# Turned maxima and turned output moved to the banks that ScalarE empties, the normalising moved to GpSimd

### Which function is being tuned?

```python
xn = _layernorm(x)                       # the attention normalises once more, with gain and bias
q = (xn @ Wq + bq).reshape(B, T, H, D // H)      # H = 16 heads of 16
k, v = ...                                       # alike
attn = jnp.einsum('bnhd,bmhd->bnmh', q, k) * scale
w = jax.nn.softmax(attn, axis=2)
y = jnp.einsum('bnmh,bmhd->bnhd', w, v).reshape(B, T, D)
# experts: top 2 of 8, softmax of their logits, plus 2 shared experts
x = x + y + ffn(xn)
```

### Which lines change?

The turned maxima and the turned output no longer use `ps_s` but `ps_t`. ScalarE copies the turned maxima with scale -1 into `shift` (before: VectorE), and copies the turned output into a new tile `o_raw` in SBUF. VectorE still takes the reciprocal of the sums, now from `o_raw`; the two multiplications go from VectorE to GpSimd, which reads `o_raw`. TensorE turns the maxima one step later in a group (step 1, before step 0) and the output one step later (step 5, before step 4); the preparation of q, k and v for a later batch lies in steps 3, 2 and 5 of their groups (before 4, 0 and 4). In each step this extra work stands ahead of the values' product (before: behind it). The wait of ScalarE on the reciprocal before it overwrites `oT` is gone, and new waits on `attn_done` guard `o_raw`.

```diff
@@ -151,6 +151,7 @@
         shift = sb("shift", [UNITS, 2, P], F32R)
         probs = sb("probs", [P, NB, GROUP, T], F32)
         oT = sb("oT", [P, T], F32)
+        o_raw = sb("o_raw", [P, T], F32)
         recip = sb("recip", [P, NB, GROUP, 2], F32)
         fence = sb("fence", [P, 1], F32)
         attn = sb("attn", [P, 2, NB, D], F32)
@@ -181,18 +182,19 @@
         pv_done = sem("pv_done")
         oT_ready = sem("oT_ready")
         recip_ready = sem("recip_ready")
+        attn_done = sem("attn_done")
 
         PARAM_DMAS = 2
         TOTAL = TOP_K + 3
         block = ctx.enter_context(nc.Block())
 
-        EXTRA = {(0, 6): "vt", (1, 4): "xa", (2, 4): "q", (3, 0): "k", (3, 4): "v"}
+        EXTRA = {(0, 1): "max", (0, 5): "out", (0, 6): "vt", (1, 1): "max", (1, 4): "xa", (2, 1): "max",
+                 (2, 3): "q", (2, 5): "out", (3, 1): "max", (3, 2): "k", (3, 5): "v"}
         LEAD_KINDS = ("xa", "q", "k", "v", "vt")
+        LEAD_MAX = len(LEAD_KINDS)
         LEAD_T = 2 * len(LEAD_KINDS) - 1
         PER_T = GROUPS * UNITS + len(EXTRA)
-        LEAD_S = 2 * UNITS + 1
-        PER_S = GROUPS * (UNITS + 1) + 2
-        assert LEAD_T % BANKS == 0 and PER_T % BANKS == 0 and 2 * PER_S % SLOTS_S == 0
+        assert LEAD_T % BANKS == 0 and PER_T % BANKS == 0 and UNITS % SLOTS_S == 0
 
         def fixed(v):
             return isinstance(v, int)
@@ -214,57 +216,51 @@
 
         def extra_at(b, g, s):
             kind = EXTRA.get((g, s))
-            if kind == "vt":
-                return kind if has_next(b) else None
-            return kind if kind and prepares(b) else None
+            there = {None: False, "vt": has_next(b), "max": not at_end(b, g), "out": not at_start(b, g)}
+            return kind if there.get(kind, prepares(b)) else None
+
+        def extras(b):
+            return sum(1 for at in EXTRA if extra_at(b, *at))
 
...
-            b = n - 1 if kind == "vt" else n - 2
-            (g, s), = [at for at, name in EXTRA.items() if name == kind]
-            off = t_off(b, g, 2 * s + 1) + 1
-            return t_base(b) + off, t_bank(b, off)
-
...
+            at, = [at for at, name in EXTRA.items() if name == kind]
+            return extra_unit(n - 1 if kind == "vt" else n - 2, *at)
+
+        def max_unit(b, g):
+            return extra_unit(b, g, 1)
+
+        def out_unit(b, g):
+            if fixed(b) and b == B:
+                at = t_base(B - 1) + GROUPS * UNITS + extras(B - 1)
+                return at, at % BANKS
+            return extra_unit(b, g, 5)
 
         def other_pair(k):
             return (k + 2) % GROUP
+
+        def s_use(b, g, k):
+            return (b * GROUPS + g + 2) * UNITS + k, k % SLOTS_S
 
         def batches(eng, body):
 
@@ -305,8 +301,8 @@
                     sp.dma_start(stack[:, g, :].bitcast(F32),
                                  terms[g * rows:(g + 1) * rows, par].bitcast(F32)).then_inc(stacks_loaded[g], 16)
 
-            def load_shift(g, par, freed):
-                sp.wait_ge(s_freed, freed)
+            def load_shift(g, par, unit):
+                sp.wait_ge(t_freed, unit + 1)
                 for j in range(GROUP):
                     row = j * ROWS + SHIFT_SLOT
                     sp.dma_start(q_stack[row:row + 1, g, :].bitcast(F32),
@@ -317,12 +313,12 @@
             sp.wait_ge(terms_set, 2)
             for g in range(GROUPS):
                 load_stacks(0, 0, g)
-            load_shift(0, 0, UNITS + 3)
+            load_shift(0, 0, LEAD_MAX)
 
             def body(b, par):
                 for g in range(GROUPS):
                     if not at_end(b, g):
-                        load_shift((g + 1) % GROUPS, (g + 1) % 2, s_use(b, par, "max", g)[0] + 1)
+                        load_shift((g + 1) % GROUPS, (g + 1) % 2, max_unit(b, g)[0])
                     if g == 1 and has_next(b):
                         load_base(b + 1, 1 - par)
                     if g == 2 and not at_start(b):
@@ -380,9 +376,23 @@
                 pool.wait_ge(total_step, step + (TOP_K + 1))
                 pool.tensor_tensor(total[:, par], total[:, par], base[:, par], ALU.add).then_inc(total_step, 1)
 
-                pool.wait_ge(s_freed, out_use(n + 1, 1 - par, 0)[0] + 1)
+                pool.wait_ge(attn_done, n * 4 + 4)
                 pool.wait_ge(total_step, step + (TOP_K + 2))
                 pool.tensor_tensor(total[:, par], total[:, par], attn[:, par], ALU.add).then_inc(total_step, 1)
+
+            def finish_output(n, g, par):
+
+                pool.wait_ge(recip_ready, n * 2 + (g // 2 + 1))
+                if not (fixed(n) and n < 2):
+
+                    pool.wait_ge(total_step, (n - 1) * TOTAL)
+                o = o_raw[:, :].rearrange("p (n j r) -> p n j r", n=NB, r=ROWS)
+                for i in range(2):
+                    dst = attn[:, par, :, (g + i) * GROUP * DH:(g + i + 1) * GROUP * DH].rearrange(
+                        "p n (j d) -> p n j d", d=DH)
+                    rb = recip[:, :, :, i:i + 1].broadcast_to([P, NB, GROUP, DH])
+                    pool.tensor_tensor(dst, o[:, :, :, i * PAIR_ROWS:i * PAIR_ROWS + DH], rb,
+                                       ALU.mult).then_inc(attn_done, 1)
 
             def split_xa(n):
                 if not (fixed(n) and n == 0):
@@ -436,15 +446,19 @@
                     scale_xn(b + 2)
                 if not at_start(b):
                     gather(b - 1)
+                    finish_output(b - 1, 2, 1 - par)
                     add_up(b - 1, 1 - par)
                 if prepares(b):
                     split_xa(b + 2)
                     split_q(b + 2, par)
+                finish_output(b, 0, par)
+                if prepares(b):
                     split_k(b + 2, par)
 
             batches(pool, body)
             take_picks(B - 1)
             gather(B - 1)
+            finish_output(B - 1, 2, (B - 1) % 2)
             add_up(B - 1, (B - 1) % 2)
 
 
@@ -517,16 +531,17 @@
                                    tile_position=(0, j * ROWS))
                 mm.then_inc(pv_done, 1)
 
-            def turn_maxima(use, at, par, maxima_at):
-
-                pe.wait_ge(s_freed, maxima_at)
-                pe.transpose(ps_s[0:UNITS, at, 0:P], maxima[:, par, :], ident[:, :]).then_inc(s_filled, 1)
-
-            def turn_output(use, at, pairs):
+            def turn_maxima(unit, at, G, par):
+
+                pe.wait_ge(s_freed, G * UNITS + UNITS)
+                t_free(unit)
+                pe.transpose(ps_t[0:UNITS, at, 0:P], maxima[:, par, :], ident[:, :]).then_inc(t_filled, 1)
+
+            def turn_output(unit, at, pairs):
 
                 pe.wait_ge(oT_ready, pairs)
-                s_free(use)
-                turn_blocks(ps_s[:, at, :], oT[:, :].rearrange("p (n q) -> p n q", q=P)).then_inc(s_filled, 1)
+                t_free(unit)
+                turn_blocks(ps_t[:, at, :], oT[:, :].rearrange("p (n q) -> p n q", q=P)).then_inc(t_filled, 1)
 
             prep("xa", 0)
 
@@ -534,15 +549,12 @@
             pe.wait_ge(consts_ready, 3)
             for kind in ("q", "k", "v", "vt"):
                 prep(kind, 0)
-            use = 0
             for G in range(2):
                 pe.wait_ge(stacks_loaded[G], 32)
                 for k in range(UNITS):
-                    scores(use, use % SLOTS_S, G, k)
-                    use += 1
-                    if (G, k) == (1, 1):
-                        turn_maxima(use, use % SLOTS_S, 0, UNITS)
-                        use += 1
+                    scores(G * UNITS + k, k % SLOTS_S, G, k)
+                    if (G, k) == (1, 3):
+                        turn_maxima(LEAD_MAX, LEAD_MAX % BANKS, 0, 0)
                     kind = {(1, 4): "xa", (1, 9): "q", (1, 12): "k", (1, 15): "v"}.get((G, k))
                     if kind:
                         prep(kind, 1)
@@ -560,7 +572,14 @@
                         scores_turned(b, g, 2 * s + 1)
                         if ahead(b, g):
                             for k in (2 * s, 2 * s + 1):
-                                scores(*s_use(b, par, "unit", g, k), g2, k)
+                                scores(*s_use(b, g, k), g2, k)
+                        kind = extra_at(b, g, s)
+                        if kind == "max":
+                            turn_maxima(*max_unit(b, g), G + 1, (g + 1) % 2)
+                        elif kind == "out":
+                            turn_output(*out_unit(b, g), b * 2 + g // 2)
+                        elif kind:
+                            prep(kind, b + (1 if kind == "vt" else 2))
                         m, h = divmod(s - PV_LAG, 2)
                         if m >= 0:
                             values(b, g, par, m, h)
@@ -568,20 +587,12 @@
                             values(b, g - 1, par, m + NB, h)
                         elif not at_start(b):
                             values(b - 1, GROUPS - 1, 1 - par, m + NB, h)
-                        if s == 0 and not at_end(b, g):
-                            use, at = s_use(b, par, "max", g)
```

(104 more changed lines are left out.)

### What does the profiler show before the change?

How to read it: one execution, slowest core, us unless ns; L and a number is a source line. 1 busy time by engine, 2 the same in 40 slices (tenths; PEclk the granted TensorE clock), 3 DMA queues, 4 the chain that set the end, 5 groups by cost and what they waited for, 6 DMA issues and landing times.

```text
span 1214.2 us, 28256 instructions
## 1 busy us (share of the span) xinstructions
PE 1087.2 (90%) x8392; PEld 605.4 (50%) x8392; DVE 998.2 (82%) x1914; ACT 873.5 (72%) x1624; POOL 615.0 (51%) x583
## 2 busy tenths in 40 slices
PE   3499999059999994899999999999999999999997
PEld 2278787047888882333444444444444444444332
DVE  6599876037888884899999999999999999999992
ACT  4456565047777771388888888888888888888887
POOL 4457777633333332334744654654653654564732
PEclk9799999569999996599999999999999999999999
DMA  7024543145666644033323332333233233323420
GB/s 230 18 86 137 191 144 125 55 122 164 186 182 182 183 138 106 15 63 89 71 64 79 73 73 65 78 74 68 67 79 70 66 74 70 78 61 70 107 46 28
DMA packets 111244, 117.67 MB, mean 97 GB/s; under 512 B 11600, under 2 KB 77520, under 8 KB 111184
## 3 DMA queue, kind: packets, MB, share of 16 engines
q1 hardware_dynamic: 102992, 100.14, 32.4%
q0 software_dynamic: 8192, 16.79, 4.6%
HBM read 47.68 MB, written 30.93 MB: 65 GB/s over the span
## 4 chain that ended last, share of the span: by engine, by line
PE 49%; DVE 4%; issue 3%; ACT 3%; POOL 2%; DMA 1%; POOLq 0%; ACTq 0%; SPq 0%; DVEq 0%
PE ps_out L514 20%; PE ps_t L501 19%; PE ps_s L492 4%; DVE maxima L684 3%; ACT probs L644 2%; PE ps_t L465 1%; PE ps_s L465 1%; PE ps_t L483 1%; PE ps_s L523 1%; PE ps_t L485 1%; ACT oT L625 1%; PE ps_t L484 1%; POOL routed L364 1%; DMA q_stack<-q_terms 0%; POOL xaT_lo L395 0%
## 5 line engine op out<-in xcount | busy, mean ns | idle before, releaser
L684 DVE TENSOR_REDUCE maxima<-ps_s 128x1 f32<-128x512 f32 x1024 | 633.2, 679 | 50.0 <-PE ps_s L492 43.5
L644 ACT ACTIVATE probs<-ps_t 128x512 f32<-128x512 f32 x1024 | 543.4, 598 | 61.9 <-PE ps_t L501 57.9
L514 PE MATMUL ps_out<-probs,v_one 128*18 128x256 f32 x4096 | 321.9, 387 | 11.1 <-ACT oT L625 8.0
L501 PE MATMUL ps_t<-q_stack,k_stack 32*128 32x512 f32 x1024 | 308.4, 497 | 1.5 <-ACT probs L644 1.4
L492 PE MATMUL ps_s<-k_stack,q_stack 32*128 32x512 f32 x1024 | 293.8, 504 | 7.4 <-DMA q_stack<-q_terms 6.1
L501 PEld LDWEIGHTS ps_t<-q_stack,k_stack 32*128 32x128 f32 x1024 | 132.4, 182 | 204.7 <-ACT probs L644 85.2
L1229 POOL DMA_INDIRECT slots_dram<-xn,slot_in x128 | 135.6, 1059 | 61.5 <-issue 41.2
L364 POOL DMA_INDIRECT routed<-routed_dram,slot_tile x128 | 123.3, 963 | 37.1 <-issue 36.1
L514 PEld LDWEIGHTS ps_out<-probs,v_one 128*18 128x18 f32 x4096 | 69.2, 96 | 138.8 <-ACT probs L644 85.9
L1424 POOL TENSOR_TENSOR t_w<-t_w_raw,t_w 128x768 fp32r<-128x768 f32 x39 | 72.2, 1850 | 130.3 <-ACT t_w L1520 130.3
L492 PEld LDWEIGHTS ps_s<-k_stack,q_stack 32*128 32x128 f32 x1024 | 128.6, 185 | 16.5 <-DVE maxima L684 8.2
(11 more groups left out here) (172 smaller groups left out, 1715.1 us busy)
## 6 DMA issues: line engine op xcount, KB each, us to landing
k_stack<-k_terms SPq DMA_DIRECT2D x64, 256.0 KB, 3.8
q_stack<-q_terms SPq DMA_DIRECT2D x64, 256.0 KB, 4.2
t_w_raw<-experts_dram SPq DMA_DIRECT2D x39, 384.0 KB, 3.3
t_xt<-slots_dram SPq DMA_DIRECT2D x39, 256.0 KB, 3.7
routed_dram<-t_y_out SPq DMA_DIRECT2D x39, 256.0 KB, 3.3
xn<-x_dram SPq DMA_DIRECT2D x16, 256.0 KB, 5.3
s_xt<-xnT SPq DMA_DIRECT2D x16, 256.0 KB, 3.0
s_res<-x_dram SPq DMA_DIRECT2D x16, 256.0 KB, 3.2
```

Of the source, the lines that this page charges most:

```text
L501: pe.matmul(ps_t[:, t_bank(b, off), :], k_stack[rows, g, m * P:(m + 1) * P], q_stack[rows, g, :], start=True, stop=True, tile_position=(j ...
L514: mm = pe.matmul(ps_out[j * ROWS:j * ROWS + 2 * PAIR_ROWS, cols], v_one[:, par, m, g * GROUP + j, c0:c0 + 2 * PAIR_ROWS], probs[:, m, j, c ...
L644: act.activation(probs[:, m, j, :], ps_t[:, t_bank(b, off), :], ACT.Exp).then_inc(t_freed, 1)
L684: dve.tensor_reduce(maxima[:, par, j * NB + n:j * NB + n + 1], ps_s[:, at, :], AX_X, ALU.max).then_inc(s_freed, 1)
```

### How long did it take before?

| | before |
|---|---|
| time, median of 3 runs | 1215.89 us (1214.72 to 1216.34) |
| the profiled execution's own time | 1216.1 us |
| its span | 1214.2 us |
| TensorE matmul busy | 1087.2 us, 90% |
| VectorE busy | 998.2 us, 82% |
| ScalarE busy | 873.5 us, 72% |
| GpSimd busy | 615.0 us, 51% |
| maxima reductions (VectorE) | 1024, 633.2 us |
| exponentials (ScalarE) | 1024, 543.4 us |

### What did the forecast say?

The prediction took VectorE to pace the attention stage. A batch of 42.9 instead of 44.2 us saves 18 us over 15 batches, the end costs 1.5 us, sum minus 16 us: 1200 us, range 1184 to 1214.

### Did it help?

The edit cost 0.54% of the run time.

The changed kernel takes 1222.84 us (median of six runs, 1219.95 to 1224.45) against 1216.2 us for the kernel before: a ratio of 1.0054, with an interval of 1.004 to 1.0068. It is slower by half a per cent, where 1200 us was forecast.

A forecast was written before the change was run, and what follows sets the result against it.

The forecast's parts named there:

- VectorE paces the kernel: Attention stage: VectorE sets the pace, with eight maxima reductions back to back in 5.02 us and 186.31 of 200 us busy.
- Two engines equally full, idle time near 3.3 us a batch, 18 us saved: Attention batches: VectorE 39.3 and ScalarE 39.6 us, idle time unchanged, so 42.9 us a batch, 1.2 saved over 15 batches.
- Putting the extra work ahead should help a little: TensorE's steps: extra work ahead of the value product feeds ScalarE earlier, a small gain with no size given.
- TensorE no longer waits for the last maximum: Turning of a group's maxima: this wait, 5.9 us in 200 us, goes; partly the cause of a 0.61 us gap.
- The very end: plus 1.5 us: End of the kernel: a ScalarE copy of 0.6 us and slower multiplications add 1.5 us.
- half idle and off the path: GpSimd: half idle, so it takes the two multiplications off the path; no separate size given.
- The other side: Attention stage: ScalarE's bursts hold turned banks, idle time outgrows the saving, 45 us a batch, about 1228 us; slower: chance 0.13.
- always busy: TensorE in the attention stage: though always shown busy, it steps at the pace of what frees its banks.

### Why was the prediction wrong?

**The premise, "VectorE paces the kernel".** It was read off VectorE's 93% and the reductions that stand back to back. With every reduction of the kernel before shortened, 42 us of VectorE's work, the kernel became only 6.9 us faster (ratio 0.9943). This is the step that failed. The chain of waits lies on TensorE, which runs its program in order, and shows no gap. A plain step costs it 0.99 us, the same step with a wait for a turned bank 1.36 us or more, and a batch adds eleven pieces of extra work with the turned maxima and output, of 0.21 to 0.90 us each. In one batch that is 32 x 0.99 + 4 x 0.21 + 4 x 0.59 + 3 x 0.90 = 37.6 us of TensorE's own, and the 6.6 us that are left to 44.2 are taken for its bank waits. The reductions were back to back because TensorE's rhythm (2.51 us for two steps, with one bank wait) lay right on VectorE's (four reductions in 2.51 us): with the reductions shortened, two such steps still took 2.51 us. It held only for plain steps. TensorE's work alone isn't the pace either: in the changed kernel 56 us less of it gave 23 us. It is tied to ScalarE by the three turned banks, and neither of the two was shortened in the kernel before.

**The main cause.** VectorE didn't set the pace, so nothing was gained in the steady stretch; and the end of the kernel grew by 5.7 us, which made a loss of it. The change takes nothing off TensorE. It does as many products, in the same 44.2 us a batch, 839 reductions in 580 us before and after. VectorE's saved time became waiting: its idle time ahead of the reductions rose from 34.4 to 54.5 us. In the changed kernel, cutting the value product by a quarter (56 us of work) gave 23 us, cutting the exponentials by an eighth (50 us) 13.5, cutting the reductions by an eighth about 2, which is within the noise, and the new copy by two thirds nothing.

**"Two engines equally full, idle time near 3.3 us a batch, 18 us saved".** The two engines did become equally full, 179.6 and 178.2 us of 200, or 39.7 and 39.4 us a batch where 39.3 and 39.6 were forecast. But a batch still took 44.2 us and not 42.9, so the term that failed is the idle time: 4.5 us a batch on the fuller engine. Idle time isn't a constant beside an engine's work; here it was whatever TensorE's period left over. Two smaller terms were off too. VectorE's 13.7 us idle of 200 before are 3.0 us a batch, not 3.3. And the operations taken off VectorE add up to 26.8 us in 580, but its busy time fell by only 19.0 (544.4 to 525.5), 1.45 us a batch and not 2.05: in the trace neighbouring operations overlap at their edges, so the groups of the kernel before add up to 555.3 us where VectorE is busy 544.4.

**"Putting the extra work ahead should help a little".** The sign was right and the size wrong. With it put back behind the value product the kernel took 1239.3 us, 15 us more than with the new order (ratios to the kernel before 1.018 and 1.0054). ScalarE then stands until the extra product is done: 12.7 us for the turned output alone in 580 us, against none with the new order, and 39.0 against 1.6 us for all extra tiles. So without the order the change would have cost 22 us, about 5.7 of them at the end, and the other 16 or so, in the steady stretch, are about what the order gave back. How much of the 16 is due to the ring, and how much to the new steps, no run shows.

**"TensorE no longer waits for the last maximum": part of the saving.** That wait went away, but a wait for a turned bank took its place. The waits of TensorE's weight loads between 600 and 1180 us (total, times, longest, us), ahead of the turned maxima (L523 before, L538 after) and of the turned products (L501 before, L515 after); first the kernel before:

```profile
PEld ps_t L501 <- ACT probs L644: 65.2, 192, 0.4
...
PEld ps_s L523 <- DVE maxima L684: 17.8, 40, 0.6
```

And the kernel after:

```profile
PEld ps_t L515 <- ACT probs L665: 117.9, 287, 0.4
...
PEld ps_t L538 <- ACT probs L665: 11.5, 47, 0.3
...
PEld ps_t L538 <- DVE maxima L710: 1.1, 3, 0.4
```

Weight loads run beside earlier products, so these sums show which wait replaced which, and not time lost.

**"The very end: plus 1.5 us", with GpSimd "half idle and off the path".** This is the step that turned no gain into a loss. The end grew by 5.7 us: 0.6 us is the new copy, and 4.9 us are the weightings of the gathered rows and two sums that GpSimd could do only after the last reciprocal. GpSimd also runs in order, and its share over the whole kernel says nothing of the last batch: its gathers stood behind multiplications that wait for the first pair's output, and began 21.5 us later. With the last batch's multiplications moved behind the gathers and its other sums, the changed kernel took 4.3 us less (ratio to the kernel before 1.0019 instead of 1.0054), and from the first exponential to the end as long as before, 708.3 against 708.1 us in one execution each.

**The other side, "ScalarE's bursts hold the turned banks ... about 1228 us".** This came nearer than the forecast: TensorE did stand at the turned banks in front of scores, and VectorE's idle time grew by what was removed (20.1 us against 19.0 us less busy in 580). It didn't grow past that, so a batch took 44.2 us and not 45, and the loss came from the end. The copy's length was not the reason: shortened from 0.60 to 0.20 us, it changed nothing. For the extra tiles it counted when TensorE hands them over; of the exponentials' length a quarter was felt.

The Trainium skill says ("Perfetto Trace Analysis", section "Identifying the Most-Contended Engine") that the busy share of matmuls is no good measure of how near TensorE is to its limit, as pipelined matmuls look smaller in the trace. The trace agrees that the share is no measure, here because it holds waits: TensorE shows 197.44 us busy of 200 before and 198.85 after, which holds its bank waits as well as its work, and only the chain told them apart. It doesn't follow that TensorE can be passed over, as the prediction did with its "always busy". The Trainium skill also says ("PSUM — Partial Sum Buffer", section "Engine vs sequencer instructions") that matmuls start and complete in program order and that GpSimd's queue is strict first in, first out. The two waits that mattered here are of that kind: scores behind a turned product that waits (0.42 us for the pair becomes 0.61 to 0.78), and gathers behind a multiplication that waits (11.15 us).

What stays open: why just 15 us return with the order, and how the new steps of the extra work (maxima, output, q, k and v) share in it. No run separates them. Of the 6.6 us by which the changed kernel is slower, the end explains 5.7; the rest is within the interval.

### What carries over to other kernels?

Before moving work off the fullest engine, shorten that engine's commonest instruction by an eighth and time it: here that would have shown a gain of 7 us where 42 us were taken away. Among engines coupled by small rings, follow the chain of waits step by step, and count what an in-order engine does between two of its waits. When work moves to an idle engine, look at its place in that engine's program in the last round, where nothing hides it.

### What did the runs show of the hardware?

- Two turned and two other score products of 32 rows run beside each other in 0.50 to 0.52 us, and the next work starts 0.43 us after the first. If the second is held by a bank, the two behind it are held as well: a plain step goes from 0.99 to 1.35 us or more.
- ScalarE's copy of 128x32 took 198 ns and that of 128x512 598 ns. The mean exponential over 448 columns took 542 ns and over 512 columns 597 ns.
- The broadcast multiplication of 128x128 took 420 ns on GpSimd from SBUF and 286 ns on VectorE from the bank with the turned output.
